# Cross-attention with a top-k search: both last evictions of a group behind the ordering, with a new order of work on GpSimd and TensorE

## What was changed

On VectorE the third eviction of a group moves behind `order`, where the fourth stood already. On TensorE the scores of the fourth tile come before `values_of` of an older group. On GpSimd the weighing between rounds is done by halves of a group, the second and third steps come before `highest`, and on SyncE the loads of the next heads come before `highest`. The total of the check is now summed by four matmuls in place of a reduction on VectorE.

```diff
--- before.py
+++ after.py
@@ -102,7 +102,6 @@
         seg8 = sb("seg8", [P, G])
         bad = sb("bad", [P, G])
         bad2 = sb("bad2", [P, G])
-        badf = sb("badf", [1, 1])
         badi = sb("badi", [1, G + 1], I32)
         mx = sb("mx", [P, 2, G])
 
@@ -331,7 +330,7 @@
             return ps[:, 4 + x % XB, :]
 
         def ps_bad(g):
-            return ps_x(g * 2 * XN)[0:1, 0:G]
+            return ps_x(g * 2 * XN)[0:1, 0:G + 1]
 
         CHAIN = [0, 1, 2, 6]
         UP = [0, 0, 4, 0]
@@ -470,12 +469,12 @@
 
             for s in range(NG + 4):
                 on = stages(s)
-                if on[1]:
-                    highest(s - 1)
                 if on[5]:
                     stacked(2 * s + 2)
                     stacked(2 * s + 3)
-                else:
+                if on[1]:
+                    highest(s - 1)
+                if not on[5]:
                     epilogue_loads(s)
 
             for b in range(B):
@@ -511,15 +510,16 @@
                 pool.drain()
                 pool.tensor_tensor(top_hl[:, :, 1], top_w[:], top_hl[:, :, 0], ALU.subtract).then_inc(s_tw, 1)
 
-            def weigh(f, stiff):
-
-                pool.tensor_tensor(i_off[:], f, f, ALU.mult)
-                pool.drain()
-                pool.tensor_scalar(i_off[:], i_off[:], stiff, None, ALU.add)
-                pool.drain()
-                pool.tensor_tensor(i_off[:], i_off[:], c_neg[:], ALU.pow)
-                pool.drain()
-                pool.tensor_tensor(w_off[:], f, i_off[:], ALU.mult)
+            def weigh(f, stiff, h):
+
+                k = col(h * QT, QT)
+                pool.tensor_tensor(i_off[:, k], f[:, k], f[:, k], ALU.mult)
+                pool.drain()
+                pool.tensor_scalar(i_off[:, k], i_off[:, k], stiff, None, ALU.add)
+                pool.drain()
+                pool.tensor_tensor(i_off[:, k], i_off[:, k], c_neg[:, k], ALU.pow)
+                pool.drain()
+                pool.tensor_tensor(w_off[:, k], f[:, k], i_off[:, k], ALU.mult)
                 pool.drain()
 
             def first_step(g, h):
@@ -530,11 +530,12 @@
                     pool.tensor_scalar(trial[:, col(t)], sgn[0][:, col(t)], nunit[:, col(t)], base[:, col(t)],
                                        ALU.mult, ALU.add).then_inc(s_thr[1], 1)
 
-            def after_first(g):
-
-                pool.tensor_scalar(f_off[:], sgn[0][:, col(g * G, G)], -1.0, AIMED, ALU.mult, ALU.add)
-                pool.drain()
-                weigh(f_off[:], STIFF0)
+            def after_first(g, h):
+
+                k = col(h * QT, QT)
+                pool.tensor_scalar(f_off[:, k], sgn[0][:, col(g * G + h * QT, QT)], -1.0, AIMED, ALU.mult, ALU.add)
+                pool.drain()
+                weigh(f_off, STIFF0, h)
 
             def gains(f, h):
 
@@ -560,10 +561,11 @@
                 pool.tensor_tensor(slope[:, k], gain[:], unit[:, c], ALU.mult)
                 pool.drain()
 
-            def after_second(g):
-
-                pool.tensor_tensor(goal[:], trial[:, col(g * G, G)], unit[:, col(g * G, G)], ALU.add)
-                weigh(f_at[:], STIFF1)
+            def after_second(g, h):
+
+                c, k = col(g * G + h * QT, QT), col(h * QT, QT)
+                pool.tensor_tensor(goal[:, k], trial[:, c], unit[:, c], ALU.add)
+                weigh(f_at, STIFF1, h)
 
             def third_step(g, h):
 
@@ -633,9 +635,14 @@
             for s in range(NG + 4):
                 on = stages(s)
                 if on[1]:
-                    first_step(s - 1, 0)
-                    first_step(s - 1, 1)
-                    after_first(s - 1)
+                    for h in range(2):
+                        first_step(s - 1, h)
+                        after_first(s - 1, h)
+                    second_step(s - 1, 0)
+                    second_step(s - 1, 1)
+                    for h in range(2):
+                        after_second(s - 1, h)
+                        third_step(s - 1, h)
                     highest(s - 1)
                 if s == NG:
                     pool.wait_ge(s_ex, 16 * B)
@@ -643,12 +650,6 @@
                         pool.tensor_tensor(xb[h].rearrange("p (n d) -> p n d", n=QT),
                                            xb[h].rearrange("p (n d) -> p n d", n=QT),
                                            bob[:].unsqueeze(1).broadcast_to([P, QT, D]), ALU.add).then_inc(s_exb, 1)
-                if on[1]:
-                    second_step(s - 1, 0)
-                    second_step(s - 1, 1)
-                    after_second(s - 1)
-                    third_step(s - 1, 0)
-                    third_step(s - 1, 1)
                 if on[2]:
                     settle(s - 2)
                 if s == NG:
@@ -964,7 +965,10 @@
                 pe.wait_ge(s_badr, g + 1)
                 if g >= 1:
                     pe.wait_ge(s_exp, g * 2 * XN - XB + 1)
-                pe.matmul(ps_bad(g), ones[:], bad[:], start=True, stop=True).then_inc(s_badc, 1)
+                pe.matmul(ps_bad(g)[:, 0:G], ones[:], bad[:], start=True, stop=True)
+                for k in range(G):
+                    mm = pe.matmul(ps_bad(g)[:, G:G + 1], ones[:], bad[:, k:k + 1], start=(k == 0), stop=(k == G - 1))
+                mm.then_inc(s_badc, 1)
 
             def scores(s, k):
                 t = s * G + k
@@ -1105,10 +1109,10 @@
                 exps(6, 9)
                 if s >= NG:
                     early_parts(s, 1)
+                if on[0]:
+                    scores(s, 3)
                 if on[3]:
                     values_of(s - 3, 0)
-                if on[0]:
-                    scores(s, 3)
                 exps(9, 12)
                 if on[3]:
                     add_parts(s - 3, 0)
@@ -1477,10 +1481,7 @@
 
             def verify(g):
                 dve.wait_ge(s_badc, g + 1)
-                dve.tensor_copy(badi[:, 0:G], ps_bad(g))
-                dve.tensor_reduce(badf[:], ps_bad(g), AX.X, ALU.add)
-                dve.drain()
-                dve.tensor_copy(badi[:, G:G + 1], badf[:])
+                dve.tensor_copy(badi[:], ps_bad(g))
                 dve.drain()
                 rows = dve.value_load(badi[0:1, G:G + 1], min_val=0, max_val=G * MOST)
                 with dve.If(rows > 0):
@@ -1528,8 +1529,6 @@
                 if on[2]:
                     select(s - 2, 3)
                     candidates(3)
-                if on[0]:
-                    evict(s, 2)
                 if s >= NG:
                     early_parts(s, 1)
                 if s >= NG:
@@ -1537,6 +1536,7 @@
                 if on[2]:
                     order(s - 2)
                 if on[0]:
+                    evict(s, 2)
                     evict(s, 3)
                     highest(s)
                 if s >= NG:
```

## The program it belongs to

```python
B, L, D = 4, 256, 128; Lk = 1601; H = 16; d_k = 8
...
scores = jnp.einsum('bhqd,bhkd->bhqk', Q, K) / math.sqrt(d_k)
topk = max(1, int(0.5 * Lk))
topk_scores, topk_idx = jax.lax.top_k(scores, topk)
sm = jax.nn.softmax(topk_scores, axis=-1)
attn = jnp.zeros_like(scores).at[b_idx, h_idx, q_idx, topk_idx].set(sm)
ctx = jnp.einsum('bhqk,bhkd->bhqd', attn, V)
...
return ctx @ Wo.T + bo
```

## Baseline

| | |
|---|---|
| time, median of 3 (lowest to highest) | 1476.16 us (1472.54 to 1477.29) |
| time of the profiled execution | 1474.76 us |
| its span | 1473.0 us |
| busy: TensorE matmul, weight load | 955.4 us (65%), 572.0 us (39%) |
| busy: VectorE | 1122.7 us (76%) |
| busy: ScalarE | 1121.0 us (76%) |
| busy: GpSimd | 908.5 us (62%) |
| mean granted TensorE clock | 0.607 of full speed |
| third eviction of three neighbouring stages starts at | 705.38, 742.94, 780.47 us (a stage is 37.5 to 37.6 us) |
| first mask of one stage starts at | 764.74 us |
| check of that stage (L1480) starts at | 763.10 us, after 1.43 us of waiting for the matmul of `marks` (L967) |

### Its profile

The page is one execution under the profiler, slowest core; times in us unless marked ns, Lnnn a source line. Parts: engine busy times, 40 slices in busy tenths (PEclk is TensorE's granted clock), DMA queues, the critical chain, the costliest instruction groups (busy, mean ns, idle before and its releaser), DMA issues. The chain is left out here.

```text
span 1473.0 us, 21854 instructions
## 1 busy us (share of the span) xinstructions
PE 955.4 (65%) x5768; PEld 572.0 (39%) x5768; DVE 1122.7 (76%) x2975; ACT 1121.0 (76%) x1676; POOL 908.5 (62%) x2394
## 2 busy tenths in 40 slices
PE   5842366777666666676666776646666666446898
PEld 4620233333333333333333333323333333324676
DVE  3657788888888888888888888799888888627132
ACT  2348889898888888888998888858989898562221
POOL 3016877777777777777777777768777777433100
PEclk9955556555555555555555555556565555556999
DMA  5621111111111111111111111101111111200000
GB/s 142 222 72 15 15 16 16 16 16 16 16 16 16 16 16 16 15 16 16 16 16 16 16 16 16 16 8 16 16 16 16 15 16 16 52 16 8 6 5 11
DMA packets 74138, 37.42 MB, mean 25 GB/s; under 512 B 44660, under 2 KB 67320, under 8 KB 73992
## 3 DMA queue, kind: packets, MB, share of 16 engines
q1 hardware_dynamic: 73992, 35.84, 13.2%
HBM read 27.95 MB, written 7.87 MB: 24 GB/s over the span
## 5 line engine op out<-in xcount | busy, mean ns | idle before, releaser
L702 ACT ACTIVATE signs<-arena,trial 128x1601 int8<-128x1601 f32 x512 | 829.4, 1627 | 118.9 <-POOL trial L558 72.1
L931 PE MATMUL ps<-qst,kst 74*128 74x256 bf16 (+1 forms) x832 | 329.6, 400 | 236.1 <-DVE drop L1502 141.6
L934 PE MATMUL ps<-ident_b,drop 128*128 128x128 bf16 (+1 forms) x1664 | 333.7, 303 | 0.0
L1285 DVE MAX8 cand<-y 128x8 f32<-128x200 f32 (+1 forms) x1024 | 287.5, 355 | 9.9 <-issue 0.4
L713 ACT ACTIVATE arena<-ps 128x512 f32<-128x512 f32 (+1 forms) x448 | 225.9, 558 | 89.2 <-PE ps L934 89.1
L1471 DVE TENSOR_SCALAR_CACHE_REDUCE arena<-ps,shift 128x1601 f32<-128x1601 f32 x128 | 240.2, 1877 | 64.1 <-PE ps L978 63.8
L949 PE MATMUL ps<-arena,V_all 128*9 128x256 f32 (+1 forms) x1664 | 214.0, 606 | 79.8 <-ACT arena L713 58.3
L934 PEld LDWEIGHTS ps<-ident_b,drop 128*128 128x128 bf16 (+1 forms) x1664 | 237.9, 143 | 47.8
L1279 DVE SCALAR_TENSOR_TENSOR y<-arena,trial 128x1601 f32<-128x1601 f32 x128 | 245.7, 1919 | 7.7 <-ACT signs L702 7.5
L978 PE MATMUL ps<-kst,qst 72*128 72x512 bf16 (+1 forms) x512 | 188.7, 520 | 94.7 <-DVE arena L1471 66.8
L931 PEld LDWEIGHTS ps<-qst,kst 74*128 74x128 bf16 (+1 forms) x832 | 120.2, 144 | 280.7 <-issue 128.8
(11 more groups left out here) (192 smaller groups left out, 1271.3 us busy)
## 6 DMA issues: line engine op xcount, KB each, us to landing
kst<-k_parts SPq DMA_DIRECT2D x192, 75.0 KB
k_parts<-arena SPq DMA_DIRECT2D x12, 400.2 KB, 4.2
arena<-in_ctxT SPq DMA_DIRECT2D x4, 800.5 KB
arena<-in_ctx SPq DMA_DIRECT2D x4, 768.0 KB
qst<-q_parts SPq DMA_DIRECT2D x192, 12.0 KB
q_parts<-arena SPq DMA_DIRECT2D x36, 64.0 KB, 1.6
qst<-tops SPq DMA_DIRECT2D x128, 0.5 KB
V_all<-in_W SPq DMA_DIRECT2D x1, 1536.0 KB
```

Source lines behind the costliest of these rows:

```text
L702: act.activation(signs[:, k, :], S_at(g, k), ACT.Sign, bias=trial[:, col(t)], scale=-1.0, accum_out=sgn[r % 2][:, col(t)]).then_inc(s_cnt[ ...
L931: pe.matmul(ps_x(x)[0:m, q:q + L], kst[0:3 * PART + 2, n % HR, c * P:c * P + m], qst[0:3 * PART + 2, n % HR, :], start=True, stop=False)
L934: mm = pe.matmul(ps_x(x)[0:m, q + t * P:q + t * P + P], drop[h * QT + t][:, c * P:c * P + m], ident_b[:], start=False, stop=(t == QT - 1))
L1285: dve.max(cand[:, k, 8 * i:8 * i + 8], y[k % 2][:, i * SEG:e])
```

## On the chip

The kernel now needs 6.9% more time.

The changed kernel takes 1577.15 us (median of 4, 1569.84 to 1581.69) against 1475.22 us for the kernel before (1472.54 to 1477.29). The ratio is 1.0687 with a 95% interval of 1.0643 to 1.0732: 102 us more, or 3.5 us for each of the 29 full stages. The forecast was 1568 us, with a range of 1540 to 1588.

A forecast was written before the change was run, and what follows sets the result against it. The prediction took the chain through the scalar engine as closing the loop, delayed by TensorE's queue: 29 full stages x 3.5 = 101 us, less some 8 us at both ends, giving 1568 us, between 1540 and 1588.

The forecast's parts named there:

- The held-up queue: TensorE: fourth scores wait for the third eviction, now behind `order`; `values_of` (3.58 us) and the weights come after them.
- Its size: Third eviction 4.2 us later, at 749.0; ScalarE's tenth exponential at 755.4 against 751.8, 3.5 us later in each stage.
- the sum of 101 us for the stages: Repeating loop: 29 full stages, each 3.5 us longer, add 101 us.
- The closing of the loop: The check and masks follow ScalarE's tenth exponential, so each stage closes with +3.5 us.
- the way to the faster side: Check not tied to ScalarE, masks start earlier, 2.4 us a stage stay: 1410 us; chance of faster 0.10.
- 2.4 us a stage from GpSimd: GpSimd's new order removes ScalarE's threshold waits of 1.66 and 0.98 us; in the loop this gain becomes waiting.
- some 8 us at the two ends: Stages at both ends, without the queue conflict, keep GpSimd's gain: some 8 us off the total.

## Afterwards

### Why the prediction was right, and where a term of it was wrong

**The main cause is the order of two moves together.** The third eviction went behind the ordering of candidates, and on TensorE the fourth scores, which wait for that eviction, went ahead of `values_of`. With these two moves alone in the kernel before, it took 1578.51 us (ratio 1.0691, 1.0673 to 1.0708), the same as the whole change (1577.15 us, ratio 1.0687). The moved eviction alone took 1482.61 us and the moved scores alone 1453.02 us, against 1473.77. Neither alone makes the loss: the two effects, +9 and -21 us, would give -12 us, and together they give +103. (In the kernel with the moved scores alone TensorE's clock was granted a little higher, 0.58 for 0.54 in the middle, so a part of the 21 us may be the clock's.)

**The held-up queue.** The prediction said that TensorE would stand before the fourth scores until the late eviction, and that `values_of` and the weights would queue behind. The trace after has 6.53 us of waiting before the fourth scores, then 1.52 us of scores and 3.58 us of `values_of` without a gap, and ScalarE idle for 5.51 us until the weights come. The work held up needed nothing from the eviction. This step was right.

**Its size.** The prediction took the vector engine's slots from the first mask to the third eviction as fixed and added 4.2 us for the ordering; it found the tenth exponential 3.5 us later in each stage. Measured from the first mask, the eviction ended 4.5 us later and that exponential started 3.6 us later. The whole time grew by 102 us, which over 29 stages is 3.5 us each, so the sum of 101 us for the stages was right. That it was right so closely is in part luck, for the stages did not all grow alike. Fifteen quiet ones in the middle went from 37.55 to 40.72 us, 3.2 us each (checks at 387.61 and 950.89 before, 415.46 and 1026.32 after). The first two intervals between checks went from 35.9 and 36.2 to 40.8 and 40.5 us, and one long one after the check at 950.89 from 54.3 to 62.1 us.

**The closing of the loop.** The prediction held that the check and the masks follow from ScalarE. In the trace after they do: the matmuls of the check stand on TensorE behind `add_parts`, which waited for ScalarE's copy until 779.99, the check came at 781.36 and the mask at 782.44. From the tenth exponential to the next first mask it was 12.93 us before (751.81 to 764.74) and 13.26 us after (769.18 to 782.44), 12.20 us in the stage before that one. So the delay was carried over to the next stage and not absorbed, as forecast. With this the way to the faster side, masks that start earlier and 2.4 us kept in each stage, did not happen. (From 1476 us, 29 x 2.4 us would lead to 1406 us, not quite to the 1410 that was given.)

**The step that failed: 2.4 us a stage from GpSimd.** The prediction valued GpSimd's new order at 2.4 us of gain in each stage, because it would take away ScalarE's two waits for thresholds; the gain would be hidden behind the queue, save for some 8 us at the two ends, a figure that it took from no row. With both moves put back, so that the rest of the change stood alone, the kernel took 1495.2 us, 19 us more than before (ratio 1.0134, 1.0115 to 1.0154). Three things were wrong in that term.

First, the waits did not go. In the stages read they went from 1.66 and 0.98 us to 1.06 and 0.73 us in the changed kernel. With both moves put back they add up to 76.0 us from 200 to 1260 us (51.6 and 24.4), against 72.4 us (45.9 and 26.5) from 200 to 1240 us before.

Second, the prediction moved half of the weighing into GpSimd's idle time, 3.17 us before the second half of the first step, and did not add up GpSimd's whole stage. The weighing of four columns in one chain of instructions became two chains on two columns each: 320 instructions more. GpSimd's busy time went from 908.5 to 984.9 us with both moves put back, 2.4 us for each of 32 groups, and to 998.9 us in the changed kernel.

Third, this made GpSimd the engine that sets the pace. With both moves put back GpSimd waited for another engine twice from 200 to 1260 us; before, it waited 41 times for ScalarE in front of the first step alone. A stage in the middle lasted 37.9 us in place of 37.55, and the first two from check to check, which lasted 35.9 and 36.2 us before, lasted 38.3 and 38.0 us. With only TensorE's order put back the changed kernel took 1498.57 us, and with only the third eviction put back 1491.68 us; GpSimd had lost its waits there too, and both stopped at the same floor.

In the changed kernel this does not show in the time, because a stage of over 40 us (first masks at 700.42, 740.97 and 782.44) is longer than GpSimd needs: it idles again before the first step, 2.12 and 1.26 us in the last stage read. The whole change and the two moves alone measured the same. So the price on the loop was counted right, and the gain off the loop had the wrong sign where it stood alone. It is also the part by which the total missed: 1568 us forecast, 1577 measured, and without the 8 us 1576. At the two ends the profiled executions show no such gain: the first check came 4.7 us later than before (170.31 for 165.66), and from the thirtieth check to the end of the program it took 3.2 us less (204.9 for 208.1).

**What the rest could have hidden.** That the loss came from GpSimd, the check or the order of loads on SyncE is ruled out by the two moves alone, which leave those three as they were. In the changed kernel the trace puts 58.1 us of TensorE's waits down to the loads of `tops`, 16 times. In the kernel with both moves alone no such row is among its long waits, and the time is the same; the wait is that for the masks, 3.6 us in either naming. How the 19 us divide between GpSimd, the check and SyncE was not tried in runs; that GpSimd alone had next to no waits left speaks for its own longer program.

### What to carry to other kernels

When an engine's in-order program is rearranged, look at what the moved instruction waits for and at everything that now stands behind it: work that needs nothing from the awaited event pays for the wait. A swap that is worth 1.5% while its input is early costs 6% once another move makes that input late (1578.51 us against 1482.61), so moves on two engines that share a semaphore are to be costed together. And before idle time on an engine is called free, add up all the work of that engine in one stage of the loop. Splitting an instruction on four columns into two on two columns has its price here even in a quiet stretch: 0.40 us for 0.20 on a small one, which takes as long on two columns as on four, and 1.44 us for 1.04 on the dearest one.

### What was not expected of the hardware

**Cost of small GpSimd instructions.** From 400 to 1100 us the power (L520) on 128x4 took 1038 to 1630 ns before (median 1044, 37 instructions), and on 128x2 707 to 3062 ns with both moves put back (median 720, 72 instructions): half the elements for 69% of the time. By the medians two halves cost 1.44 us where one whole cost 1.04. Over the whole program the price was higher, 137.0 us for 128 instructions against 73.4 us for 64, since many of the halves were stretched.

**The same small instruction is stretched beside some of VectorE's.** In the kernel with both moves put back the power took 0.71 us at best, but 1.81 us at 737.92, just as VectorE ran its masks:

```profile
...
737.67 2.02 DVE L1503 TENSOR_SCALAR drop<-arena,thr 128x1601 bf16<-128x1601 f32 x2 [0.92 <-issue]
...
```

The masks end at 739.69 and the power at 739.73. The longest power, 3.06 us at 983.57, began while VectorE ran a `TENSOR_TENSOR` on two inputs (983.41, 1.83 us) and ended with the first of the two masks behind it (from 985.53). The Trainium skill, page "SBUF — State Buffer", section "SBUF: two separate sides", says that VectorE and GpSimd share one pair of ports: when VectorE runs in a two-port mode, or reads two inputs from SBUF, whichever of the two engines starts first holds the pair for its whole instruction. The stretched durations agree with that; no run here isolates it. It makes the early half of the weighing dearer than its rows from a quiet stretch say.

**TensorE's clock.** After a long wait TensorE was granted more in one stretch read. Windows of the kernel after (busy us of each engine, granted clock, DMA):

```profile
...
715.00:728.00 13.00, 6.33 (x41) 2.41 (x40) 10.62 (x42) 7.38 (x11) 10.09 (x34) 0.50 0.08 22
729.00:739.00 10.00, 6.38 (x56) 3.66 (x54) 5.75 (x16) 10.00 (x17) 6.33 (x20) 0.83 0.13 27
743.00:753.00 10.00, 7.01 (x41) 4.84 (x42) 9.93 (x17) 8.94 (x13) 7.77 (x21) 0.50 0.08 3
...
```

In 715 to 728 us, with 6.67 us of waiting for the eviction, the clock was 0.50, which is the level of 1.2 GHz. In the 10 us that followed it was 0.83 on average, so part of them was at 2.4 GHz: the next four scores took 0.85 us (at 731.81) in place of 1.54, and `values_of` 2.91 in place of 3.58. Such a stage was 40.4 us long (third eviction at 720.78 and 761.20). The mean over the program, 0.602, is about that of before (0.607), and from 388 to 950 us, in the repeating stages, it is 0.56 for 0.54. So a lower clock is not what makes the kernel 102 us longer.
